# The gate product of the last feed-forward by seven block products, with the lookup masks on ScalarE

**Profile.** How to read it: one execution, slowest core, us unless ns; L and a number is a source line. 1 busy time by engine, 2 the same in 40 slices (tenths; PEclk the granted TensorE clock), 3 DMA queues, 4 the chain that set the end, 5 groups by cost and what they waited for, 6 DMA issues and landing times.

```text
span 3580.8 us, 43559 instructions
## 1 busy us (share of the span) xinstructions
PE 3460.8 (97%) x15948; PEld 2313.5 (65%) x15976; DVE 2088.7 (58%) x3587; ACT 1136.6 (32%) x2075; POOL 1147.8 (32%) x1188
## 2 busy tenths in 40 slices
PE   7999999999999999988999889999999999999997
PEld 5665667766776677666888766665665565555554
DVE  6784444444444444455777878744454336888875
ACT  3443322222222222222111134424343334444430
POOL 4555343434344443433233345510011101121211
PEclk9999999999999999999999999999999999999999
DMA  5001000000000000000000200011010000111101
GB/s 187 30 1 42 1 30 1 30 1 30 1 30 30 1 30 1 13 16 1 24 13 24 54 26 13 1 50 37 18 37 21 26 18 24 36 47 36 48 18 47
DMA packets 88943, 97.93 MB, mean 27 GB/s; under 512 B 24448, under 2 KB 63744, under 8 KB 88096
## 3 DMA queue, kind: packets, MB, share of 16 engines
q1 hardware_dynamic: 88736, 95.14, 8.7%
HBM read 90.94 MB, written 4.19 MB: 27 GB/s over the span
## 4 chain that ended last, share of the span: by engine, by line
PE 89%; DVE 7%; issue 2%; ACT 1%; POOL 1%; DMA 0%; SPq 0%; DVEq 0%; POOLq 0%; another core or an unknown queue 0%; ACTq 0%
PE pp L1812 37%; PE ou L1969 11%; PE ou L1812 6%; PE sc L1812 5%; PE ou L2093 5%; PE pp L2013 5%; PE ou L2062 5%; PE sc L1895 3%; PE tr L1913 3%; PE ou L1930 2%; PE ou L1948 2%; PE sc L1902 1%; PE sc L1884 1%; DVE small L1703 1%; DVE X L1713 1%
## 5 line engine op out<-in xcount | busy, mean ns | idle before, releaser
L1812 PE MATMUL pp<-HT,W 128*128 128x512 f32 (+1 forms) x3392 | 1096.7, 477 | 21.4 <-DMA W<-hd_v 10.1
L1812 PEld LDWEIGHTS pp<-HT,W 128*128 128x128 f32 x3392 | 544.1, 193 | 474.4 <-issue 459.8
L1081 POOL TENSOR_TENSOR E<-E,small 128x512 f32<-128x512 f32 x256 | 264.6, 1055 | 1073.1 <-DVE small L1487 1073.1
L1053 POOL TENSOR_TENSOR SW<-SW,AUX 128x512 f32<-128x512 f32 x160 | 203.9, 1274 | 381.7 <-ACT SW L1218 381.6
L1217 ACT ACTIVATE SW<-pp 64x512 f32<-64x512 f32 x160 | 95.2, 595 | 656.8 <-PE pp L1812 656.7
L1812 PE MATMUL ou<-W,OT 128*128 128x512 f32 x640 | 285.4, 593 | 0.6 <-ACT OT L1369 0.6
L1223 ACT ACTIVATE E<-E 128x512 f32<-128x512 f32 x256 | 160.2, 629 | 376.6 <-DVE E L1596 375.4
L1536 DVE TENSOR_TENSOR QT<-pp,AUX 128x512 f32<-128x512 f32 x128 | 88.1, 689 | 304.8 <-ACT SW L1218 304.8
L1812 PEld LDWEIGHTS pp<-W,HT 128*128 128x128 f32 x1792 | 234.2, 191 | 16.3 <-issue 15.8
L1812 PE MATMUL pp<-W,HT 128*128 128x128 f32 (+1 forms) x1792 | 237.8, 290 | 0.0
L1594 DVE TENSOR_REDUCE small<-sc 128x8 f32<-128x512 f32 (+1 forms) x256 | 175.9, 687 | 89.4 <-PE sc L1884 43.7
(11 more groups left out here) (203 smaller groups left out, 5537.9 us busy)
## 6 DMA issues: line engine op xcount, KB each, us to landing
W<-cross_q SPq DMA_DIRECT2D x8, 1024.0 KB, 5.5
W<-cross_o SPq DMA_DIRECT2D x8, 1024.0 KB, 8.5
W<-cross_q SPq DMA_DIRECT2D x8, 768.0 KB, 4.8
W<-cross_o SPq DMA_DIRECT2D x8, 768.0 KB, 7.3
X<-x_tok SPq DMA_DIRECT2D x4, 1024.0 KB, 14.9
HT<-ctx_T SPq DMA_DIRECT2D x4, 1024.0 KB, 15.7
HT<-ctx_T SPq DMA_DIRECT2D x16, 256.0 KB, 5.0
out<-X SPq DMA_DIRECT2D x4, 1024.0 KB, 4.3
```

Source lines behind the costliest of these rows:

```text
L1053: pool.tensor_tensor(sw3, sw3, sinv, ALU.mult).then_inc(s_swsin, 1)
L1081: pool.tensor_tensor(e3, e3, rinv[:, n % 4, 0:blocks].unsqueeze(2).to_broadcast([P, blocks, 512 // blocks]), ALU.mult).then_inc(s_prob, 1)
L1812: ins = pe.matmul(ps, lhsT, rhs, start=i == 0, stop=i == len(pairs) - 1)
```

**Starting point.**

| what | value |
|---|---|
| time, median of 3 runs | 3583.14 us (3580.61 to 3583.88) |
| the profiled execution | 3582.57 us, span 3580.8 us |
| mean granted TensorE clock | 0.988 |
| TensorE busy, whole span | 3460.8 us (97%) |
| from 3250 to 3350 us: TensorE, VectorE, ScalarE, GpSimd busy | 100.00, 85.00, 42.44, 18.54 us of 100 |
| VectorE's down adds, 128x512 with a PSUM bank | 684 ns each |
| VectorE's multiplies by up, 128x512 | 685 ns each |
| VectorE's lookup masks, 128x1024 | 492 ns each |
| VectorE's adds of 128x256 with a PSUM bank, in the earlier feed-forward | 414 ns each |

**Computes.**

```python
def dequant_nf4(q, absmax, shape):
    w = NF4_CODE[q.reshape(-1)]
    w = w.reshape(-1, BLOCK) * absmax[:, None]
    return w.reshape(shape)
...
Wg = dequant_nf4(gate_q, gate_absmax, (M, HD))     # 1792 x 512
Wu = dequant_nf4(up_q, up_absmax, (M, HD))         # 1792 x 512
Wd = dequant_nf4(down_q, down_absmax, (HD, M))     # 512 x 1792
g = jnp.einsum('bsh,mh->bsm', x, Wg)
u = jnp.einsum('bsh,mh->bsm', x, Wu)
h = jax.nn.silu(g) * u
return jnp.einsum('bsm,hm->bsh', h, Wd)
```

**Modification.** The gate product of a task is done by seven block products over halves of the 512 inner values, the 256 columns and the 512 tokens, with 256 tokens a block. GpSimd forms four sums of the gate weights for each set and four sums of the inputs for each group ahead of it. The blocks' results are added up in SBUF: ScalarE copies block 0 and takes the silu of block 2, VectorE does five adds, and ScalarE then takes the silu of the remaining 768 columns in one instruction, once VectorE's last add is done. The two up halves become steps of their own (`GU`) behind the four gate steps. The masks of the lookup steps from the start of this stage on are written by ScalarE (Relu with a bias, in two alternating tiles) and no longer by VectorE. Of a task's six lookup steps, two now stand in front of each multiply by up, and one behind each of two down steps, where before all six stood behind down steps.

```diff
@@ -505,9 +505,17 @@
                 task.n = self.g1s
                 self.g1s += 1
                 task.ou_before = self.count("ou")
-                task.gate = self.use("pp", ("act",), 2)
+                task.gate = []
                 task.up = self.use("sc", ("dve",), 2)
-            self.add("G1", task=task, part=part)
+            s = self.add("G1", task=task, part=part)
+            s.gate = []
+            for k in range(2 * part, min(2 * part + 2, 7)):
+                s.gate += self.use("pp", ("act",) if k in (0, 2) else ("dve",), 1)
+            task.gate += s.gate
+
+        def up(task, c):
+
+            self.add("GU", task=task, part=c)
 
         def g2(task, part):
 
...
@@ -519,6 +527,8 @@
 
         for part in range(4):
             g1(tasks[0], part)
+        for c in range(2):
+            up(tasks[0], c)
         for i, task in enumerate(tasks):
             following = tasks[i + 1] if i + 1 < len(tasks) else None
             if following:
...
@@ -528,7 +538,11 @@
             for part in range(3):
                 if following:
                     g1(following, part + 1)
+                if following and part == 2:
+                    up(following, 0)
                 g2(task, part)
+            if following:
+                up(following, 1)
             self.finish_norm()
         g2(tasks[-1], 3)
         self.finish_norm()
...
@@ -547,8 +561,10 @@
             count = 0
             if s.kind == "D" and s.task.kind == CROSS1 and not (s.task.last_group and s.tiles[0]):
                 count = (4 if s.task.last_group else 1 if s.tiles[0] else 3) if i > freed else 2 if s.task.last_set or s.tiles[0] else 1
+            elif s.kind == "GU":
+                count = 2
             elif s.kind == "G2":
-                count = (2, 2, 1, 1)[s.part]
+                count = s.part % 2
             end = min(at + count, limit)
             s.pieces = (at, end)
             at = end
...
@@ -650,13 +667,15 @@
         silu = PTf.rearrange("p (r c n) -> p r c n", r=2, c=2)
         hgate = OTf.rearrange("p (r c n) -> p r c n", r=2, c=2)
         hgate_sums = VR[:, :, :].rearrange("p r (k n) -> p r k n", k=4)
+        silu_flat = PTf.rearrange("p (r n) -> p r n", r=2)
+        gate_held_first = SUMf[:, 3072:3584].rearrange("p (r n) -> p r n", r=2)
         down_sums = Ef.rearrange("p (r k n) -> p r k n", r=2, k=4)
         gate_held = QTf.rearrange("p (g i n) -> p g i n", g=GROUPS, i=2)
         dq = [AUX[:, 0:3072], W[:, 5120:8192], W[:, 0:3072]]
         dq_q = SWf.bitcast(I32)
         dq_s = AUX[:, 3072:4096]
         dq_b = VBf[:, 0:512].bitcast(BF16)
-        dq_mask = VBf[:, 512:1024].bitcast(U16)
+        dq_masks = [VBf[:, 512:1024].bitcast(BF16), W[:, 3072:3584].bitcast(BF16)]
         dq_odd = KR[:, 1024:1536].bitcast(U16)
         before_gates = next(s for s in steps if s.kind == "G1").pieces[0]
         early_pairs = before_gates // PAIRS * (PAIRS - 1) + max(before_gates % PAIRS - 1, 0)
...
@@ -666,6 +685,10 @@
             if n < early_pairs:
                 return (W[:, 3584:4608], PT[:, 1, :])[n % 2]
             return SUMf[:, 1024 * (n % 3):1024 * (n % 3) + 1024]
+
+        def dq_mask(n):
+
+            return dq_masks[n % 2 if n >= early_pairs else 0]
 
         def x_cols(stage, c, group):
 
...
@@ -714,6 +737,25 @@
         def w1_blocks(w1):
 
             return [w1[:, 2 * r:2 * r + 2, c * P:(c + 1) * P] for c in range(2) for r in range(2)]
+
+        def gate_sums_of(sub):
+
+            buf = W[:, 8192:9216] if sub % 2 else KR[:, 0:1024]
+            return buf.rearrange("p (k c n) -> p k c n", k=4, c=2)
+
+        def block_sums(group):
+
+            area = paired[:, :, group * GB:(group + 1) * GB, 0, :].rearrange("p k (c b) s -> p k c b s", c=2)
+            return [area[:, k] for k in range(4)]
+
+        def last_blocks(group):
+
+            at = group * GB
+            return [paired[:, 2 * r:2 * r + 2, at + h:at + h + 4, 1, :] for r in range(2) for h in (0, 4)]
+
+        def by_quarter(w):
+
+            return [w[:, 2 * r:2 * r + 2, c * P:(c + 1) * P] for c in range(2) for r in range(2)]
 
         def held_of(group):
 
...
@@ -1151,6 +1198,37 @@
                     pool.tensor_tensor(t[:, 1, :], t[:, 0, :], a11, ALU.subtract).then_inc(s_hsum, 1)
                     pool.wait_ge(s_hsum, 4 * task.n + 3)
                     pool.tensor_tensor(t[:, 3, :], a12, t[:, 1, :], ALU.subtract).then_inc(s_hsum, 1)
+                if st.kind == "LNT" and st.stage == 4:
+                    b11, b12, b21, b22 = last_blocks(st.group)
+                    t = block_sums(st.group)
+                    pool.wait_ge(by_act["tr"], st.tr[-1].act)
+                    pool.tensor_tensor(t[0], b12, b11, ALU.subtract).then_inc(s_bsum, 1)
+                    pool.wait_ge(s_bsum, 4 * st.group + 1)
+                    pool.tensor_tensor(t[1], b22, t[0], ALU.subtract).then_inc(s_bsum, 1)
+                    pool.tensor_tensor(t[2], b22, b12, ALU.subtract).then_inc(s_bsum, 1)
+                    pool.wait_ge(s_bsum, 4 * st.group + 2)
+                    pool.tensor_tensor(t[3], b21, t[1], ALU.subtract).then_inc(s_bsum, 1)
+                sums_ahead = None
+                if st.kind == "D" and st.task is cross_tasks[-1] and st.tiles[0] == 0:
+                    sums_ahead = 0
+                    pool.wait_ge(full["sc"], st.sc_before)
+                if st.kind == "G1" and st.part == 0 and st.task.group == GROUPS - 1 and st.task.sub + 1 < FSETS:
+                    sums_ahead = st.task.sub + 1
+                    if sums_ahead == 1:
+                        pool.wait_ge(full["ou"], plan.set_done[n_sets - 1])
+                    else:
+                        pool.wait_ge(full["pp"], gate_tasks[GROUPS * (sums_ahead - 1) - 1].gate[-1].n + 1)
+                if sums_ahead is not None:
+                    sub = sums_ahead
+                    a11, a12, a21, a22 = by_quarter(dq[sub % 3][:, 0:1024].rearrange("p (c n) -> p c n", c=KC))
+                    t = gate_sums_of(sub)
+                    pool.wait_ge(s_dqd, 3 * sub + 1)
+                    pool.tensor_tensor(t[:, 0], a21, a22, ALU.add).then_inc(s_gwsum, 1)
+                    pool.wait_ge(s_gwsum, 4 * sub + 1)
+                    pool.tensor_tensor(t[:, 1], t[:, 0], a11, ALU.subtract).then_inc(s_gwsum, 1)
+                    pool.tensor_tensor(t[:, 2], a11, a21, ALU.subtract).then_inc(s_gwsum, 1)
+                    pool.wait_ge(s_gwsum, 4 * sub + 2)
+                    pool.tensor_tensor(t[:, 3], a12, t[:, 1], ALU.subtract).then_inc(s_gwsum, 1)
                 if st.kind == "G1" and st.part == 0 and st.task.group == 0:
                     task = st.task
                     w = dq[task.sub % 3][:, 2048:3072].rearrange("p (c n) -> p c n", c=2)
...
@@ -1246,17 +1324,22 @@
                     if n == early_pairs:
                         act.wait_ge(full["ou"], gate_tasks[0].ou_before)
                     if n >= 2:
-                        act.wait_ge(s_pick, n - 1)
+                        act.wait_ge(s_pick, n - 2 if n >= early_pairs + 3 else n - 1)
                     dst = dq_pair(n)
                 act.activation(dst, dq_odd, ACT.Identity, bias=even_code[:, k:k + 1],
                                scale=float(STEP[k])).then_inc(s_pair, 1)
+                if k and n >= early_pairs:
+                    if k == 1 or n == early_pairs:
+                        act.wait_ge(s_dqb, m + 1)
+                    act.wait_ge(s_pick, n - 1 if n > early_pairs else n)
+                    act.activation(dq_mask(n), dq_b, ACT.Relu, bias=below_code[:, k - 1:k]).then_inc(s_dqe, 1)
                 if k == 0:
                     if m:
                         act.wait_ge(s_pick, m * (PAIRS - 1))
                     act.wait_ge(s_dqq, 16 * (m + 1))
                     act.activation(dq_b, dq_q, ACT.Copy).then_inc(s_dqb, 1)
 
-            act.wait_ge(s_init, 3 + PAIRS)
+            act.wait_ge(s_init, 2 + 2 * PAIRS)
             late = None
             for st in steps:
                 if st.kind == "POS":
...
@@ -1402,17 +1485,27 @@
                         act.wait_ge(full["tr"], u.n + 1)
                         act.activation(chosenT[:, c, :], bank("tr", u)[:, 0:256].bitcast(BF16),
                                        ACT.Copy).then_inc(by_act["tr"], 1)
-                if st.kind == "G1" and st.part in (0, 2):
-                    task = st.task
-                    u = task.gate[st.part // 2]
+                if st.kind == "G1" and st.part in (0, 1):
+                    task = st.task
+                    r, u = task.n % 2, st.gate[0]
                     if task.n >= 2:
                         act.wait_ge(by_dve["sc"], gate_tasks[task.n - 2].up[1].dve)
                     elif task.n:
                         act.wait_ge(s_pick, early_pairs)
+                    elif st.part == 0:
+                        act.wait_ge(full["ou"], gate_tasks[0].ou_before)
                     act.wait_ge(full["pp"], u.n + 1)
```

(96 more changed lines are left out.)

**Outcome.** Slower: a run takes 2.4% more time than it did.

| | median | lowest to highest | ratio to before (95% interval) |
|---|---|---|---|
| before | 3582.14 us | 3580.61 to 3583.88 | |
| with the change | 3669.66 us | 3668.91 to 3670.31 | 1.0244 (1.0226 to 1.0262) |

The change makes the kernel 87.5 us slower. The profiled execution has a span of 3667.2 us, 86.4 more than before.

A forecast was written before the change was run, and what follows sets the result against it. The prediction took TensorE as the bound before, and a 20.85 us loop through ScalarE's silu and VectorE's lookups as the bound after. 3583 + 24.5 - 4.6 = 3603 us, between 3566 and 3624.

The forecast's parts named there:

- TensorE gets 0.86 us back in a task: Last feed-forward: gate in seven blocks costs 6.02 us instead of 6.88, so a task needs 18.91 us of TensorE.
- A loop, and not TensorE, sets the period: Tasks with lookups: the loop between last gate adds, not TensorE's 18.91 us, sets the period, 1.08 us more than before.
- The loop takes 20.85 us: Last gate add to the next: links sum to 21.05 us, taken as 20.85 because back-to-back VectorE instructions overlap a little.
- 24.5 us for 22.7 tasks: Loss in tasks with lookups: some 136 lookup steps, six per task, fill 22.7 tasks and cost 24.5 us.
- The stage begins as before: Entry of the last feed-forward: the prediction gave it no separate cost.
- The last tasks gain 4.6 us: End of the last feed-forward: the last 5.3 tasks have no lookups and gain 0.86 us each, 4.6 us.
- The masks: VectorE loses about five masks and gains five 256-column adds, so its load hardly changes.
- The way to the other side: ScalarE's values ready in time: all 28 tasks gain 0.86 us, kernel takes 3559 us; chance of faster 0.21.

**Why the prediction had the sign right and the size wrong.**

The forecast was 3603 us, between 3566 and 3624. The kernel took 3669.66 us, where it had taken 3582.14.

**The main cause.** ScalarE works through its queue in order. The change puts the pair values and masks of two lookup steps, which need nothing from the present gate product, behind a silu of 768 columns, which needs all of it, and VectorE has to do those lookups before it may multiply by up. In the changed kernel VectorE stood idle for 3.04 us after its last gate add and 0.76 us more before the second lookup (start us, us, engine, line, operation):

```profile
3254.10 1.32 DVE L1564 COPY_PREDICATED AUX<-W,SUM 128x1024 f32<-128x1024 uint16 x1 [3.04 <-ACT W L1335]
...
3256.18 1.32 DVE L1564 COPY_PREDICATED AUX<-VB,SUM 128x1024 f32<-128x1024 uint16 x1 [0.76 <-ACT VB L1335]
```

The delay reaches the second multiply, GpSimd's sums, the down block and so TensorE: a task took 22.73 us on average, against 19.78 before. With only the silu moved behind those two lookups in ScalarE's queue, VectorE's waits for masks fell from 88.1 to 7.4 us over some 20 tasks, a task took 19.63 us and the kernel 3591.71 us in place of 3669.66. With the lookups put back behind the down steps it took 3613.9 us. With the gate product done directly again it took 3631.71 us, as the silu then waited for TensorE with the same lookups behind it. With the masks put back on VectorE it took 3658.07 us. The four gains, 78, 56, 38 and 12 us, add up to more than the 87.5 us of the loss, so they overlap.

**TensorE gets 0.86 us back in a task.** Seven blocks for the gate in place of the time of eight were to save this much. Right as a price: two blocks lie 0.87 us apart, and the two tasks behind the last lookup that no layer norm disturbed took 18.96 and 18.95 us, by their silus. It could not show while TensorE waited.

**A loop, and not TensorE, sets the period.** The prediction followed one from VectorE's last gate add over the silu, the lookups and both multiplies, GpSimd's sums and TensorE's down blocks to the next last gate add. Right: TensorE was busy for only 395 of 450 us in the middle of the stage. VectorE's idle time at the first lookup was forecast as 3.03 us and measured 3.04.

**The loop takes 20.85 us.** This is the step that failed first: the measured mean is 22.73 us, so 20 tasks lost 59.0 us where the forecast had 24.5 us for 22.7 tasks. Two terms were too small.

The first is GpSimd. Its three sums behind the second multiply were put at 2.2 us, by the 0.73 us of one sum in the kernel before. In 15 of 20 tasks they were done 3.5 us or more after that multiply, since the second one falls into a copy under mask of VectorE and takes 1.8 us beside it. In the other five tasks it took 0.73 us, and all three were done after 2.4. The Trainium skill, GPSIMD Engine Reference, section 1 (Specifications), says that GpSimd shares its SBUF interfaces with VectorE, with contention when a VectorE instruction has two SBUF inputs; the trace agrees with 1.81 against 0.73 us. An error the other way hid a part of this: the stretch from the last gate add to the end of the second multiply adds up to 12.1 us in the forecast and took 11.3 in the tasks of 21.8 us, as the copies took 1.31 us in place of 1.38 and instructions that follow each other on one engine overlap by about 0.1 us.

The second is the end of a matrix, as the sum treated every lookup alike. There ScalarE must wait for VectorE to take the next codes, 35.9 us over 14 such waits from 3095 to 3545 us. Its copy of block 0 of the gate product stands behind this in its queue, and TensorE waited ten times for the PSUM bank that the copy frees:

```profile
PE pp L2198 <- ACT SUM L1499: 22.7, 10, 2.7
...
ACT W L1329 <- DVE KR L1538: 20.4, 8, 2.9
...
ACT AUX L1329 <- DVE KR L1538: 15.5, 6, 2.9
```

The columns are the total us, the number of waits and the longest one. The six tasks without a wait for codes took 21.7 to 21.8 us from silu to silu. Of the 14 with one, seven took 21.9 to 22.1 us, six 23.6 to 23.8 and one 25.2.

Both terms hang on the main cause in large part. With the silu moved, the second sum took 1.8 us in five of 20 tasks only, and TensorE never waited for the copy of block 0, though ScalarE's waits for codes stayed (49.5 us).

**The stage begins as before.** The forecast had no term for the entry, and the first three tasks lost 22.7 us. The seven blocks need more of VectorE and GpSimd there: VectorE's first gate add stood behind a layer norm, and the input sums of a group stood behind other sums in GpSimd's queue.

```profile
3003.64 3.78 PE L2198 MATMUL pp<-HT,KR 128*128 128x256 f32 x8 [6.89 <-DVE SUM L1869]
...
3080.32 2.05 PE L2198 MATMUL pp<-HT,KR 128*128 128x256 f32 x4 [3.77 <-POOL HT L1207]
```

In the second line four records take 2.05 us instead of 1.03: TensorE had stood idle for 3.77 us, and from 3080.3 to 3083.5 us the granted clock was 0.55, for the most part the lower of its two levels (1.2 GHz), and 1.00 again from 3083.5 to 3090 us. With the silu moved the first three tasks took 68.6 us, against 81.4, so more than half of this loss has the main cause too. What stays is 9.8 us over before; no run took its parts singly.

**The last tasks gain 4.6 us.** Wrong in sign: from the 24th task on the kernel lost 7.4 us. The forecast let TensorE set the pace there, which held for the two tasks of 18.96 and 18.95 us. But the last two silus came 20.7 and 23.85 us after the one before: VectorE has the layer norms of the groups there in front of gate adds that free the banks, and TensorE waited 4.2 us for such adds.

**The masks.** The forecast said that VectorE's load hardly changes, and it fell a little: 311 us busy of 450, or 15.7 us for a task of 22.73, against 336 of 396, or 16.8 us for a task of 19.78. The Trainium skill, ScalarE: Activation LUTs, section Rules for kernel authors, advises VectorE for relu because it is up to about three times faster in bf16; the trace agrees, 1.13 us for a mask on ScalarE and 0.49 on VectorE. But since the silu was the reason that the values came late, putting the masks back on VectorE moved the time by only 12 us.

**The way to the other side.** If ScalarE's values were ready in time, the kernel was to take 3559 us, faster than before. With the silu moved they nearly were, and the kernel took 3591.71 us. The period was 19.63 and not 18.91 us, and the entry and the end still cost 9.8 and 4.0 us more than before.

**What to carry to other kernels.**

When work is moved to an engine with an in-order queue, look not only at its free time but at what stands in front of the work there: a job that could be done early must not stand behind one that waits for the present result. Before a task's period is taken from the busiest engine, follow one loop from a result back to itself across all engines, as the chain of waits does, with each engine's own lines beside it, and price each link where it will run, not where it ran before. Price the first and last rounds of a stage by themselves.

**What the runs showed of the hardware that had not been expected.**

A GpSimd sum of two 128x256 tiles in SBUF and a VectorE copy under mask of 128x1024 get in each other's way, and the one that starts second takes longer. In the changed kernel the copy started 0.04 us ahead: it kept its 1.30 us, and the sum took 1.81 us in place of 0.73.

```profile
3263.25 1.30 DVE L1564 COPY_PREDICATED AUX<-W,SUM 128x1024 f32<-128x1024 uint16 x1
3263.29 1.81 POOL L1262 TENSOR_TENSOR VR<-VR,OT 128x256 f32<-128x256 f32 x1
```

In the kernel before, the sum started 0.24 us ahead: it took 0.79 us, and the copy 1.71.

```profile
3215.15 0.79 POOL L1186 TENSOR_TENSOR VR<-OT,VR 128x256 f32<-128x256 f32 x1
3215.39 1.71 DVE L1470 COPY_PREDICATED AUX<-VB,SUM 128x1024 f32<-128x1024 uint16 x1
```

So it went in all 15 overlaps of the first kind in the changed kernel and in all 22 of the second kind in the kernel before.
